# Wide value matmuls, SyncE spread, pipelined last pairs, and the softmax sum divided out in the logarithm

## The chip, the cores and the metric

One core of one Trainium2 chip. The metric is the device time of one launch in microseconds (us), taken from several runs; lower is better. Engines: TensorE (PE, its weight loads PEld), VectorE (DVE), ScalarE (ACT), GpSimd (POOL), and SyncE (SP), which here only issues transfers.

## What is computed

32 sequences of 128 tokens with 256 features, all in fp32, go through two blocks. The first is an attention of 16 heads whose scores are damped by distance, with a feed-forward part; the second is a Mamba-2 block and a cross attention of 8 heads. Cut to what the change touches:

```python
# first block, 16 heads of 16 features
scores = q @ k.T / 4
s_ = softmax(where(k_index < q_index, scores, NEG))        # strictly causal
rest = sum(s_) - cumsum(s_)                                # over the keys
effect = clip(exp(-softplus(gamma) * sqrt(rest * |i - j|)), 1e-5, 1e5)
attn = softmax(where(allow, scores * effect, NEG))
x = layer_norm(query + (attn @ v) @ Wo.T + bo)             # then feed-forward, layer_norm
# second block
h = x + mamba2(rms(x))                                     # in_proj, conv, scan over time, gate, out_proj
q, k, v = ln(h) @ Wq, enc @ Wk, enc @ Wv                   # 8 heads of 32 features
out = h + softmax(q @ k.T / sqrt(32)) @ v @ Wo
```

## The kernel before

Two sequences make a **pair**; there are 16 pairs. A pair's work is cut into named steps, and the table `AT` gives each step a slot t between 0 and 242. A **round** has 64 slots, and four pairs are in flight: while pair i has its slots 0 to 63 (first attention), pair i-1 has 64 to 127 (rest of it and feed-forward), pair i-2 has 128 to 191 (Mamba), and pair i-3 has 192 to 255 (cross attention). `run` (L303) writes out, engine by engine, the steps in slot order, in one slot the oldest pair first. So `AT` is the order written by hand in which each engine does its work; an engine never runs ahead of a step that waits, and semaphores tie the engines together. Rounds 0 to 3 and the three after the last pair has started are unrolled, the rest is a loop.

A pair's first attention has 8 **units**, each of one sequence and 4 heads, every 6 slots. A unit goes: score (PE, L1092 to L1098), max1 (DVE, L807), exp1 and take (ACT, L549, L543), scan (DVE, L812: the running sum of the exponentials, with their total in the last column), recip (DVE, L817: one over the total), dist (POOL: L454 multiplies the running sum by the distances and gammas; L457 goes over the result again and multiplies by the reciprocals), log, root, eff (ACT, L555, L559, L563: ln, exp(0.5 x), exp(-x), that is the square root and then the damping), dec (DVE, L821), max2 (DVE, L827), less2 (POOL, L443), turn (PE, transposes, L1058), exp2 (ACT, L568), av (PE, L1115: values). dec0, e0 and e1 have two buffers each, so at most two units are between dist and turn.

The query projection qp leaves q in a bank of PSUM. ScalarE writes it to q0 with every second head at zero (L532), and four transfers issued from ScalarE's own queue (L537) spread it to q0m, where each head's rows stand alone among zeros; the first scores wait for them. Behind them in ScalarE's order stands xnT (L601) of the pair two rounds older, which opens that pair's Mamba projections xbc0 to xbc2 (printed as mamba at L1025).

In av, four matmuls per unit take the 128x128 weights e1 and one head's values with a column of ones: 17 columns (L1115). The cross attention has 4 units, every 9 slots, all in the one PSUM bank `cross`: score3 (L1065, with 64 rows of a query that holds every second head at zero), max3, less3, turn3, exp3, av3 (33 columns, L1249), co. A unit starts when the one before has left the bank. k1, v1, t_h, q1, t_co and wo1 use that bank too. The profile lists an fp32 matmul as two passes: 4 matmuls are "x8".

SyncE's queue: loads of a pair's xT and cT (`load_a`, after v_proj of the pair before), cTc (`load_c`), xin (`load_x`), and the store of a finished pair.

Of the kernel before, what the change touches and what calls it, by code (L numbers as in the profile page):

```python
# [17 lines left out]

# [9 lines left out]
ALU = mybir.AluOpType  # L28
# [17 lines left out]
H1, DH1 = 8, 32  # L46
EPS = 1e-5
# [12 lines left out]
    "qp": 1, "q": 0, "kp": 2, "k": 1, "vp": 28, "v": 30, "score": 5, "max1": 7, "take": 12, "exp1": 11, "scan": 14,  # L60
    "recip": 16, "dist": 14, "log": 20, "root": 20, "eff": 21, "dec": 23, "max2": 24, "less2": 22, "turn": 27,
# [5 lines left out]
    "dt_raw": 149, "dt_pos": 155, "dt_abs": 149, "dt_exp": 150, "dt_log": 153, "sp": 156, "decay": 157,  # L67
# [25 lines left out]
def build(nc, a, out):  # L93
# [4 lines left out]
    with ctx:  # L98
# [130 lines left out]
        e3 = sb("e3", [P, 1, 4 * P])  # L229
        rz3 = sb("rz3", [P, 4])  # L230
        co = sb("co", [P, PAIR, D])
        res = co


        scores = [bank("scores0"), bank("scores1")]
# [1102 lines left out]
```

## Time and profile before

| what | value |
|---|---|
| median of 3 runs (lowest, highest) | 1583.86 us (1583.35, 1585.25) |
| the profiled execution, its own time | 1590.81 us |
| its span, first to last instruction | 1589.0 us |
| TensorE busy, granted clock over the span | 1416.8 us (89%), 0.902 |
| VectorE, ScalarE, GpSimd busy | 1170.2 (74%), 1057.4 (67%), 635.1 us (40%) |
| DMA | 53.99 MB, mean 34 GB/s |

The page's times are of one execution and of its span. Busy time is that in which an engine has an instruction under way; time in which it only waits or issues transfers isn't in it. A row "A <- B" says that A stood idle until B ended. The granted clock is a share of 2.4 GHz; in single stretches it is 1.00 or 0.50 (1.2 GHz), and a figure between is a mean over time. A row with "ACTq" or "SPq" is an engine's queue issuing a transfer. For the stretches below: the query projection of pair 15, the last, starts at 1316.8 us, and a steady round's work recurs every 89.8 us.

### The profile page before, as it was taken

The numbers are of one execution on the slowest core, as the hardware profiler recorded it, in microseconds if no ns is written. First come the engines' busy times: TensorE is split into PE (matmuls) and PEld (weight loads), VectorE is DVE, ScalarE is ACT, GpSimd is POOL, SyncE is SP. The second block draws the span as 40 slices with busy tenths as digits, with TensorE's granted clock in tenths as the row PEclk, the third lists the DMA queues.
The fourth block names the chain that finished last, engine by engine and source line by source line (L and its number), as shares of the span: only waits on it lengthen the run. The fifth ranks groups of instructions, "written<-read, shape, count | busy, mean of one in ns | idle before, by whom it ended". The sixth has DMA issues, their size and how long they took to land.

```text
span 1589.0 us, 26010 instructions
## 1 busy us (share of the span) xinstructions
PE 1416.8 (89%) x8392; PEld 1224.8 (77%) x8392; DVE 1170.2 (74%) x2161; ACT 1057.4 (67%) x2549; POOL 635.1 (40%) x514
## 2 busy tenths in 40 slices
PE   3667799999999999999999999999999999998776
PEld 2667687887878797888879797888879797877564
DVE  2847786959697886969597886959697887955531
ACT  2546657767686867768686867768686767763621
POOL 3446352535345352535345352535345352621000
PEclk8569889999999999999999999999999999999975
DMA  6001101110101000110101101110101101000000
GB/s 215 14 20 31 50 1 27 48 28 28 47 27 41 32 20 26 46 26 27 46 27 37 36 20 26 45 28 27 46 27 33 40 20 26 33 7 34 33 8 7
DMA packets 33065, 53.99 MB, mean 34 GB/s; under 512 B 5249, under 2 KB 23169, under 8 KB 30721
## 3 DMA queue, kind: packets, MB, share of 16 engines
q1 hardware_dynamic: 25216, 28.19, 5.6%
q10 hardware_dynamic: 7808, 25.30, 5.2%
q8 instruction: 21, 0.34, 0.1%
q14 instruction: 20, 0.16, 0.0%
HBM read 40.76 MB, written 4.33 MB: 28 GB/s over the span
## 4 chain that ended last, share of the span: by engine, by line
PE 62%; DVE 15%; ACT 10%; issue 7%; ACTq 3%; POOL 1%; DMA 1%; SPq 0%; DVEq 0%; POOLq 0%
PE mamba L1025 13%; PE ffn L1145 7%; PE ffn L1025 7%; PE scores L1096 5%; PE cross L1025 4%; PE attn_out L1115 4%; PE cross L1065 3%; PE mamba L1191 3%; PE turned L1058 3%; PE cross L1249 3%; ACTq L537 2%; DVE e L812 2%; ACT q L532 2%; PE cross L1058 2%; DVE xh L785 2%
## 5 line engine op out<-in xcount | busy, mean ns | idle before, releaser
L454 POOL TENSOR_TENSOR dec<-e,distg 128x512 f32<-128x512 f32 x128 | 166.9, 1304 | 444.1 <-DVE e L812 286.9
L443 POOL TENSOR_TENSOR dec<-dec,m 128x512 f32<-128x512 f32 x128 | 142.3, 1112 | 110.3 <-DVE m L827 110.3
L457 POOL TENSOR_TENSOR dec<-dec,rz 128x512 f32<-128x512 f32 x128 | 161.2, 1259 | 47.9 <-DVE rz L817 40.4
L899 DVE SCALAR_TENSOR_TENSOR acc<-mamba,convw,acc 128x254 f32<-128x254 f32 (+2 forms) x288 | 115.4, 469 | 87.5 <-ACT acc L615 87.5
L812 DVE TENSOR_TENSOR_SCAN e<-keep,e 128x516 f32<-128x516 f32 x128 | 168.3, 1315 | 0.1
L549 ACT ACTIVATE e<-scores,m 128x128 f32<-128x128 f32 x512 | 145.2, 373 | 18.5 <-DVE m L807 18.5
L1096 PEld LDWEIGHTS scores<-k,q0m 128*128 128x128 f32 x1024 | 142.5, 201 | 7.7 <-issue 0.6
L1115 PEld LDWEIGHTS attn_out<-v,e 128*128 128x128 f32 x1024 | 133.4, 199 | 16.9 <-issue 10.2
L1096 PE MATMUL scores<-k,q0m 128*128 128x128 f32 x1024 | 142.5, 285 | 0.0
L1025 PE MATMUL mamba<-xnT,win 128*128 128x256 f32 x384 | 115.2, 462 | 30.5 <-ACT xnT L601 30.0
L1115 PE MATMUL attn_out<-v,e 128*128 128x17 f32 x1024 | 132.4, 262 | 8.4 <-DVE att L835 3.9
L568 ACT ACTIVATE e<-turned 128x512 f32<-128x512 f32 x128 | 75.5, 590 | 87.4 <-PE turned L1058 87.2
L1025 PEld LDWEIGHTS mamba<-xnT,win 128*128 128x128 f32 x384 | 87.3, 234 | 47.8 <-issue 24.9
L555 ACT ACTIVATE dec<-dec,tiny_c 128x512 f32<-128x512 f32 x128 | 92.2, 721 | 45.3 <-POOL dec L457 45.3
L821 DVE SCALAR_TENSOR_TENSOR dec<-dec,sc 128x512 f32<-128x512 f32 x128 | 114.7, 896 | 7.1 <-ACT dec L563 7.0
L1058 PE MATMUL turned<-ident,dec 128*128 128x128 f32 x512 | 89.9, 304 | 30.5 <-POOL dec L443 30.5
L1145 PE MATMUL ffn<-w,hT 128*128 128x256 f32 x512 | 115.7, 379 | 0.0
L490 POOL TENSOR_TENSOR ez<-zc,ez 128x512 f32<-128x512 f32 x32 | 50.4, 1573 | 149.0 <-ACT ez L641 149.0
L807 DVE TENSOR_REDUCE m<-scores 128x4 f32<-128x512 f32 x128 | 87.1, 680 | 30.0 <-PE scores L1096 30.0
L1145 PEld LDWEIGHTS ffn<-w,hT 128*128 128x128 f32 x512 | 95.0, 190 | 11.6
L1058 PEld LDWEIGHTS turned<-ident,dec 128*128 128x128 f32 x512 | 66.8, 158 | 38.9 <-issue 32.4
L1025 PE MATMUL ffn<-bT_hi,w_hi 128*128 128x256 f32 x256 | 87.7, 343 | 6.7 <-DVE hT L854 6.7
(180 smaller groups left out, 3581.6 us busy)
## 6 DMA issues: line engine op xcount, KB each, us to landing
decay_all<-decay_d ACTq DMA_DIRECT2D x16, 1024.0 KB, 4.7
q0m<-q ACTq DMA_DIRECT2D x64, 128.0 KB, 2.4
xT<-in_xT SPq DMA_DIRECT2D x16, 256.0 KB, 2.6
cT<-in_cR SPq DMA_DIRECT2D x16, 256.0 KB, 2.9
xin<-in_x SPq DMA_DIRECT2D x16, 256.0 KB, 2.7
cTc<-in_cT SPq DMA_DIRECT2D x16, 256.0 KB, 2.6
out<-co SPq DMA_DIRECT2D x16, 256.0 KB, 2.2
win<-in_win SPq DMA_DIRECT2D x1, 1288.0 KB
```

Of the source, the lines that this page charges most:

```text
L443: V.tensor_tensor(out_, in_, m.unsqueeze(2).broadcast_to([P, 4, P]), ALU.subtract).then_inc(done.sem, 1)
L454: V.tensor_tensor(d, e0[:, u % 2, :, 0:P], heads(distg[:, u % 4, :]), ALU.mult).then_inc(distanced.sem, 1)
L457: V.tensor_tensor(d, d, rz[:, u % 2, :].unsqueeze(2).broadcast_to([P, 4, P]), ALU.mult).then_inc(normed.sem, 1)
L549: last = S.activation(e0[:, u % 2, n_, 1:P + 1], scores[u % 2][:, n_ * P:(n_ + 1) * P], ACT.Exp, bias=m1[:, u % 2, n_:n_ + 1])
L812: V.tensor_tensor_scan(e, keep[:], e, 0.0, ALU.mult, ALU.add).then_inc(cumulated.sem, 1)
L821: V.scalar_tensor_tensor(dec0[:, u % 2, :], dec0[:, u % 2, :], 1e-5, sc0[:, u % 4, :], ALU.max, ALU.mult).then_inc(decayed.sem, 1)
L899: V.scalar_tensor_tensor(o, x_[:, :, 0:P - back], convw[:, m, k:k + 1], o, ALU.mult, ALU.add).then_inc(tap_done.sem, 1)
L1025: last = M.matmul(out_, w, x_, start=(n_ == 0), stop=(n_ == len(terms) - 1))
L1058: last = M.transpose(bank_[:, n_ * P:(n_ + 1) * P], src[:, n_ * P:(n_ + 1) * P], ident[:])
L1096: last = M.matmul(scores[u % 2][:, n_ * P:(n_ + 1) * P], q0m[:, n_ // 2, 2 * j + n_ % 2, b * P:(b + 1) * P], k0[:, n_ // 2, b * P:(b + 1) ...
L1115: last = M.matmul(attn_out[:, hd * (DH0 + 1):(hd + 1) * (DH0 + 1)], e1[:, u % 2, n_ * P:(n_ + 1) * P], v0[:, b, hd, :], start=True, stop=True)
L1145: last = M.matmul(ffn[:, b * D:(b + 1) * D], hT[:, k, b * P:(b + 1) * P], w2[:, k, :], start=(k == 0), stop=(k == FM - 1))
```

## The change

- **Values.** v0 gets 5 more heads' room and v1 two, filled with ones. av's matmul takes six heads' columns from its own on (102 columns), av3's three (99). The columns beyond its own head are overwritten by later heads' matmuls or lie in gaps that nobody reads; to that end the second eight heads' outputs stand 85 columns further on.
- **Spread.** The four q0m transfers go from ScalarE's queue to SyncE's, after `load_a` and a wait for q_ready, for every pair but 0.
- **Softmax sum.** L457 is gone. The logarithm takes the reciprocal as its scale, which is one value per partition and head, so it is four instructions of 128 columns in place of one of 512.
- **Cross attention.** q1 has four variants, one per head of a group of four, each with its 32 rows among zeros, and is written in four pieces of 32 rows by 512 columns with the fixed scale; the scores read all 128 rows. ca_ln's weight and bias, before folded into wq1 and qb1 in the set-up, are applied while xh3T is copied (two instructions of 256 columns for one of 512). xh3 now shares co's buffer, so cen3 waits for the store of the pair before.
- **End.** For pairs 14 and 15 the four cross units each have a bank of their own (the two score banks, turned, attn_out, which the first attention no longer needs) and buffers of their own, at offsets given by `LAST`; k1 and v1 are projected some 25 slots before the scores.
- **Order.** `AT` is new in nearly every entry.

```diff
-    "qp": 1, "q": 0, "kp": 2, "k": 1, "vp": 28, "v": 30, "score": 5, "max1": 7, "take": 12, "exp1": 11, "scan": 14,
+    "qp": 1, "q": 3, "kp": 2, "k": 3, "vp": 21, "v": 24, "score": 5, "max1": 6, "take": 14, "exp1": 12, "scan": 14,
...
-    "cen2": 125, "x2": 128, "sq": 127, "xn": 128, "t_xn": 131, "xnT": 129, "resid": 132, "xbc0": 132, "conv0": 133,
+    "cen2": 127, "x2": 128, "sq": 130, "xn": 127, "t_xn": 132, "xnT": 131, "resid": 133, "xbc0": 133, "conv0": 134,
...
-    "k1": 188, "k1ev": 186, "v1": 190, "v1ev": 191, "mom3": 186, "rs3": 190, "cen3": 191, "t_h": 193, "xh3T": 191,
-    "q1": 194, "q1ev": 196, "score3": 201, "max3": 203, "less3": 204, "turn3": 206, "exp3": 205, "av3": 207,
+    "k1": 187, "k1ev": 190, "v1": 193, "v1ev": 194, "mom3": 186, "rs3": 186, "cen3": 189, "t_h": 195, "xh3T": 195,
+    "q1": 197, "q1ev": 198, "score3": 201, "max3": 202, "less3": 204, "turn3": 206, "exp3": 206, "av3": 208,
...
+LAST = {
+    "k1": ("score3", [-25]), "k1ev": ("score3", [-22]), "v1": ("score3", [-24]), "v1ev": ("score3", [-19]),
+    "score3": ("score3", [0, 1, 2, 3]), "max3": ("score3", [1, 2, 3, 4]), "less3": ("score3", [2, 3, 5, 7]),
+    "turn3": ("score3", [3, 5, 6, 8]), "exp3": ("score3", [4, 6, 8, 9]), "av3": ("score3", [5, 7, 9, 10]),
+    "co": ("score3", [6, 8, 10, 11]),
+}
...
+        def ends(p):
+
+            return isinstance(p, int) and p >= NP - 2
...
+        def bank3(p, v):
+            return [scores[0], scores[1], turned, attn_out][v] if ends(p) else cross
...
+        def spread_q(queue, p):
+
+            queue.wait_ge(q_ready.sem, q_ready.at(p, 1))
+            for j in range(4):
+                queue.dma_start(q0m[32 * j:32 * (j + 1), :, 2 * j:2 * j + 2, :],
+                                q0[32 * j:32 * (j + 1), :, :, :]).then_inc(q_spread.sem, 16)
...
                 load_a(i)
+                spread_q(eng, i)
...
+            V.memset(q1[:].rearrange("q c n t -> q (c n t)"), 0.0)
...
-                    pool.wait_ge(distanced.sem, distanced.at(p, u + 1))
-                    pool.wait_ge(recip1.sem, recip1.at(p, u + 1))
-                    V.tensor_tensor(d, d, rz[:, u % 2, :].unsqueeze(2).broadcast_to([P, 4, P]),
-                                    ALU.mult).then_inc(normed.sem, 1)
...
-                    act.wait_ge(normed.sem, normed.at(p, u + 1))
-                    S.activation(dec0[:, u % 2, :], dec0[:, u % 2, :], ACT.Ln, bias=tiny_c[:]).then_inc(log_d.sem, 1)
+                    act.wait_ge(distanced.sem, distanced.at(p, u + 1))
+                    act.wait_ge(recip1.sem, recip1.at(p, u + 1))
+                    for n_ in range(4):
+                        part = dec0[:, u % 2, n_ * P:(n_ + 1) * P]
+                        last = S.activation(part, part, ACT.Ln, bias=tiny_c[:], scale=rz[:, u % 2, n_:n_ + 1])
+                    last.then_inc(log_d.sem, 1)
...
-                        last = M.matmul(attn_out[:, hd * (DH0 + 1):(hd + 1) * (DH0 + 1)],
-                                        e1[:, u % 2, n_ * P:(n_ + 1) * P], v0[:, b, hd, :], start=True, stop=True)
+                        at_ = hd * (DH0 + 1) + (n_ // 2) * GAP0
+                        last = M.matmul(attn_out[:, at_:at_ + WIDE0 * (DH0 + 1)], e1[:, u % 2, n_ * P:(n_ + 1) * P],
+                                        v0[:, b, hd:hd + WIDE0, :].rearrange("q n d -> q (n d)"), start=True, stop=True)
...
+                    if ends(p):
+                        pe.wait_ge(att_ready.sem, att_ready.at(NP - 1, PAIR))
+                        if ends(p - 1):
+                            pe.wait_ge(co_ready.sem, co_ready.at(p - 1, UC))
...
+                        last = M.matmul(bank3(p, v)[:, n_ * P:(n_ + 1) * P],
+                                        q1[:, n_ // 2, 2 * jj + n_ % 2, b * P:(b + 1) * P],
+                                        k1[:, n_ // 2, b * P:(b + 1) * P], start=False, stop=n_ == 3)
```

## Rows read from the trace of the kernel before

**Rows 1.** Stretches: length, busy us of each engine, granted clock, DMA share, GB/s.

```profile
0.00:239.00 239.00, 166.88 (x903) 148.71 (x904) 155.24 (x258) 127.64 (x291) 109.85 (x99) 0.79 0.18 55
...
239.00:1406.00 1167.00, 1105.85 (x6815) 963.20 (x6815) 934.72 (x1736) 857.27 (x2083) 513.37 (x406) 0.94 0.10 32
...
1406.00:1589.00 183.00, 144.09 (x679) 112.90 (x676) 80.24 (x168) 72.54 (x176) 11.92 (x9) 0.79 0.05 18
```

**Rows 2.** All of TensorE's waits of this kind: total us, times, longest us.

```profile
PE mamba L1025 <- ACT xnT L601: 30.0, 15, 3.6
```

**Rows 3.** Timeline of ScalarE at the start of one round: start, us, line, count.

```profile
690.42 1.92 ACT L532 ACTIVATE q<-scores,qb,half 128x256 f32<-128x256 f32 x4
...
692.37 2.56 ACTq L537 DMA_DIRECT2D q0m<-q  x4
...
695.04 0.60 ACT L601 ACTIVATE xnT<-ffn 128x512 f32<-128x512 f32 x1 [2.70 <-issue]
```

**Rows 4.** Timeline of TensorE at the turn of two rounds.

```profile
605.77 5.40 PE L1025 MATMUL mamba<-xnT,win 128*128 128x256 f32 x16 [1.98 <-ACT xnT L601]
...
783.20 0.60 PE L1051 MATMUL ffn<-ident,s 128*128 128x128 f32 x4
...
786.57 3.95 PE L1025 MATMUL mamba<-xnT,win 128*128 128x256 f32 x10 [1.98 <-ACT xnT L601]
```

**Rows 5.** Timeline of VectorE, xn of the same turn.

```profile
780.34 0.62 DVE L875 TENSOR_SCALAR s<-x,ms 128x256 f32<-128x256 f32 x2 [2.88 <-ACT ms L524]
```

**Rows 6.** Timeline of SyncE's queue, and the landing time of the q0m transfers.

```profile
671.06 0.42 SPq L371 DMA_DIRECT2D cT<-in_cR  x1
...
DMA to landing us min/median/max: 2.4/2.4/8.9
```

**Rows 7.** Chain of waits, pieces of TensorE in a middle round: start, us, passes.

```profile
723.09 1.08 PE cross L1065 x8
...
747.56 0.89 PE scores L1096 x8
...
767.57 0.80 PE attn_out L1115 x8
...
768.86 3.46 PE ffn L1145 x16
```

**Rows 8.** Groups by form: line, shapes, count, busy us, mean ns of one.

```profile
L457 POOL TENSOR_TENSOR dec<-dec,rz 128x512 f32<-128x512 f32 x128 | 161.2, 1259 | 47.9 <-DVE rz L817 40.4
...
L549 ACT ACTIVATE e<-scores,m 128x128 f32<-128x128 f32 x512 | 145.2, 373 | 18.5 <-DVE m L807 18.5
...
L555 ACT ACTIVATE dec<-dec,tiny_c 128x512 f32<-128x512 f32 x128 | 92.2, 721 | 45.3 <-POOL dec L457 45.3
...
L821 DVE SCALAR_TENSOR_TENSOR dec<-dec,sc 128x512 f32<-128x512 f32 x128 | 114.7, 896 | 7.1 <-ACT dec L563 7.0
...
L419 POOL MEMSET q0m<- 128x4096 f32 x1 | 3.5, 3511 | 0.3 <-POOLq L1331 0.3
```

**Rows 9.** Two stretches in the middle of one round, as rows 1.

```profile
725.70:735.70 10.00, 8.29 (x52) 7.28 (x51) 9.97 (x16) 9.14 (x23) 7.53 (x5) 0.85 0.31 106
...
735.70:745.70 10.00, 9.74 (x69) 9.19 (x69) 10.00 (x14) 7.61 (x20) 5.44 (x4) 0.84 0.00 0
```

**Rows 10.** VectorE's line 821: ns min/median/max.

```profile
L821 DVE SCALAR_TENSOR_TENSOR dec<-dec,sc x128: 651/691/1687, 40.3 to 1405.4; 128x512 f32<-128x512 f32 x128
```

**Rows 11.** Timeline of GpSimd and VectorE, one overlap of the two.

```profile
729.92 2.02 POOL L457 TENSOR_TENSOR dec<-dec,rz 128x512 f32<-128x512 f32 x1
...
731.03 1.46 DVE L906 TENSOR_TENSOR acc<-acc,esig 128x512 f32<-128x512 f32 x1
```

**Rows 12.** The last rounds: pair 15's Mamba part; its four cross units; one unit.

```profile
1470.00:1545.74 75.74, 59.63 (x264) 45.52 (x263) 37.02 (x76) 34.85 (x84) 5.39 (x4) 0.82 0.06 22
...
1545.74:1580.14 34.40, 21.42 (x85) 16.69 (x85) 4.66 (x12) 6.95 (x20) 0.00 (x0) 0.54 0.00 0
...
1553.49:1562.37 8.88, 5.63 (x21) 4.37 (x22) 1.17 (x3) 1.74 (x5) 0.00 (x0) 0.50 0.00 0
```

More of the change, by code:

```diff
@@ L19 @@
+import math
 from contextlib import ExitStack
@@ L231, in build @@
         co = sb("co", [P, PAIR, D])
-        res = co
+        res = xh3 = co
         scores = [bank("scores0"), bank("scores1")]
@@ L324, in unit, with unit3, once3, sc3_ @@
             return u if r == 0 and 0 <= u < n else None
-        def unit3(t, name):
-            return unit(t, name, UC, US3)
+        def ends(p):
+            return isinstance(p, int) and p >= NP - 2
+        def unit3(t, name, p):
+            if ends(p) and name in LAST:
+                ref, offsets = LAST[name]
+                return offsets.index(t - AT[ref]) if t - AT[ref] in offsets else None
+            return unit(t, name, UC, US3)
+        def once3(t, name, p):
+            return unit3(t, name, p) == 0
+        def bank3(p, v):
+            return [scores[0], scores[1], turned, attn_out][v] if ends(p) else cross
+        def sc3_(p, v):
+            return sc0[:, v, :] if ends(p) else sc3[:, 0, :]
+        def e3_(p, v):
+            return (dec0 if v < 2 else e1)[:, v % 2, :] if ends(p) else e3[:, 0, :]
         def flat(t):
@@ L534, in attention @@
                     last.then_inc(q_ready.sem, 1)
-                    act.wait_ge(q_ready.sem, q_ready.at(p, 1))
-                    for j in range(4):
-                        act.dma_start(q0m[32 * j:32 * (j + 1), :, 2 * j:2 * j + 2, :],
-                                      q0[32 * j:32 * (j + 1), :, :, :]).then_inc(q_spread.sem, 16)
+                    if isinstance(p, int) and p == 0:
+                        spread_q(act, p)
                 u = unit(t, "take")
@@ L767, in set_up_biases @@
                 dve.wait_ge(set_up.sem, n[0])
-                for c in range(KC):
-                    for par in range(2):
-                        step(V.tensor_tensor(qb1[:, c, par:par + 1], cross[:, c:c + 1], half32[:, par:par + 1], ALU.mult))
                 step(V.tensor_tensor(b1[:], b1[:], cross[:, KC:KC + FM], ALU.add))
@@ L997, in _, with set_up_ffn_bias @@
             pe.wait_ge(set_up.sem, SETUP_A)
-            def set_up_query_bias():
+            def set_up_ffn_bias(lo, hi):
                 pe.wait_ge(loaded.sem, ALL_LOADED)
-                for c in range(KC):
-                    for k in range(KC):
-                        M.matmul(cross[:, c:c + 1], wq1[:, k, c * P:(c + 1) * P], lb_c[:, k:k + 1],
-                                 start=(k == 0), stop=(k == KC - 1))
-            def set_up_ffn_bias(lo, hi):
                 pe.wait_ge(set_up.sem, SETUP_TENSOR)
@@ L1058, in turn_heads @@
                     last = M.transpose(bank_[:, n_ * P:(n_ + 1) * P], src[:, n_ * P:(n_ + 1) * P], ident[:])
-                return last
-            def score(bank_, q, k, r0, nrow, b, first=True):
-                for c in range(KC):
-                    for par in range(2):
-                        n_ = 2 * c + par
-                        last = M.matmul(bank_[:, n_ * P:(n_ + 1) * P], q[r0:r0 + nrow, c, par, b * P:(b + 1) * P],
-                                        k[r0:r0 + nrow, c, b * P:(b + 1) * P], start=first,
-                                        stop=first or n_ == 3)
                 return last
@@ L1233, in cross_ @@
                         pe.wait_ge(q1_ready.sem, q1_ready.at(p, 1))
-                    else:
+                    elif not ends(p):
                         pe.wait_ge(co_ready.sem, co_ready.at(p, v))
-                    M.matmul(cross[:].rearrange("q (n k) -> q n k", n=4), ident_b[:],
+                    if ends(p) and v == 0:
+                        pe.wait_ge(k1_ready.sem, k1_ready.at(p, 1))
+                        pe.wait_ge(v1_ready.sem, v1_ready.at(p, 1))
+                    M.matmul(bank3(p, v)[:].rearrange("q (n k) -> q n k", n=4), ident_b[:],
                              padmask[:].unsqueeze(1).broadcast_to([P, 4, P]), start=True, stop=False)
-                    score(cross, q1, k1, 64 * (v % 2), 64, v // 2, first=False).then_inc(scored3.sem, 1)
-                v = unit3(t, "turn3")
+                    b, jj = divmod(v, 2)
+                    for n_ in range(4):
+                        last = M.matmul(bank3(p, v)[:, n_ * P:(n_ + 1) * P],
+                                        q1[:, n_ // 2, 2 * jj + n_ % 2, b * P:(b + 1) * P],
+                                        k1[:, n_ // 2, b * P:(b + 1) * P], start=False, stop=n_ == 3)
+                    last.then_inc(scored3.sem, 1)
+                v = unit3(t, "turn3", p)
                 if v is not None:
                     pe.wait_ge(less3.sem, less3.at(p, v + 1))
-                    turn_heads(cross, sc3[:, 0, :]).then_inc(turned3.sem, 1)
-                v = unit3(t, "av3")
+                    turn_heads(bank3(p, v), sc3_(p, v)).then_inc(turned3.sem, 1)
+                v = unit3(t, "av3", p)
                 if v is not None:
```

115 lines of the change are left out of this document (63 added, 52 removed), and 22 rows, old and new, of the table AT.

## The prediction, made before the changed kernel was seen to run

> **What bounds the kernel now.** First the profile by stretches [rows 1]: 239 us of filling up (rounds 0 to 2), 1167 us of steady rounds (3 to 15), 183 us of running empty. The 13 steady rounds take 89.8 us each. In them TensorE is busy 1105.85 of 1167 us; VectorE has 71.9, ScalarE 65.9 and GpSimd 39.5 us of work a round. TensorE is the bound, in two ways: it idles 61.15 us (4.7 a round), and its granted clock is 0.94, so 0.06 x 1167 = 70 us (5.4 a round) are lost at the lower of its two levels, 1.2 instead of 2.4 GHz. A round without either would take 79.7 us.
>
> Then TensorE's waits. The largest that comes back is that of the first Mamba projection for xnT: 30.0 us in 15 times [rows 2]. ScalarE's timeline says why: q0 is written (1.92 us), then ScalarE's own queue issues the four q0m transfers, 2.56 us, and the xnT copy stands behind them, 2.70 us idle on issue [rows 3]. TensorE idles 1.98 us each time, and the 16 passes behind it take 5.40 us [rows 4], though 16 passes of the same width take 3.46 where the clock is high [rows 7]: the clock is low after that wait.
>
> **The turn of a round.** The change takes the four issues off ScalarE and reorders the slots. I lay the new order onto the old times. t_xn starts at 783.20 [rows 4]; in the new order q1 (8 passes of 256 columns, half of 3.46 = 1.73) comes behind it and av.6 (0.80) ahead, so it could start at 782.27. Its operand is ready at 780.34 + 0.62 = 780.96 [rows 5]. It ends at about 782.7 (half of 0.89 for four passes of 128 [rows 7]). ScalarE: xnT 0.60, now ahead of q0's 1.92 [rows 3]: 785.2. SyncE waits for q_ready and issues four: 0.42 each as its own loads, or 0.64 as ScalarE's 2.56 for four; then 2.4 us until the last has landed [rows 6]: 789.3 to 790.2. TensorE meanwhile has q1 1.73, xbc0 and xbc1 3.46, turn.7 0.44: 788.3. So xnT's wait goes, and **what is late next is q0m**: score.0 waits 1.0 to 1.9 us. Before, score.0 started at 786.57 + 5.40 + 0.44 = 792.4. Saved: 2.2 to 3.1; if the low clock now falls behind the new wait, its 1.9 us (5.40 - 3.46) are not saved, and 0.3 is left. I take 2.7, the middle of the first pair, since q1 now fills TensorE ahead of xbc0. Behind SyncE's new wait stand the loads of cTc (used at slot 59) and xin (used a round later) and the store, which waits for slot 52: covered by tens of us. The loads of the next pair stay ahead of it. ScalarE's q0 write is no longer started before xnT; that is in the sum.
>
> **Wide value matmuls.** Per pair 8 units of 8 passes go from 17 to 102 columns, and 4 x 8 from 33 to 99. Eight passes of 17 columns take 0.80 us, eight of 128 take 0.89 [rows 7]: at most 8 x 0.09 = 0.7, and 4 x 0.09 = 0.4 for the others. The cross scores now read 128 rows, not 64: 1.08 to 0.89, 4 x 0.19 = 0.8 saved. Net +0.3, less what the fuller passes may do for the clock, which I count at nothing; I take +0.2. The Trainium skill speaks against this part: TensorE: Matmul & The Clock Gate, Back-to-back issue gap, has the spacing of lone matmuls grow with their columns. By it 85 columns more at 2.4 GHz are an estimated 35 ns a pass, 2.3 us a pair, and 0.9 for the cross units, 51 us over 16 pairs, which would leave the change 27 us worth of gain; the trace's 11 ns between 17 and 128 columns says that most of it is hidden, and the measurement decides.
>
> **Log, GpSimd's second pass, other pieces.** Each unit loses 1.26 us on GpSimd; ScalarE pays four 128-column logs for one of 512: 8 units x (145.2 - 92.2)/128 us = 3.3 a pair [rows 8]. xh3T in two halves: two of q0's four pieces, 0.96, for one copy of 0.60 [rows 3], +0.4; q1 in four pieces as before, 0 to +0.3; the issues -2.6. ScalarE gets about 1.2 us more of work, 67 of 89.8: no bound on average. A unit's chain from dist to dec gets shorter by 1.26 - 0.42 = 0.84.
>
> The middle of a round is tight: at 725.7 to 735.7 TensorE is idle 1.7 us at clock 0.85, and the next 10 us have 0.84, another 3.1 us; VectorE is busy 9.97 and 10.00 of 10, ScalarE 9.14 of 10 in the first [rows 9]. So I don't give the change these 4.8 us. VectorE's line 821 has a median of 691 ns [rows 10] and a mean of 896 [rows 8], which is 1.6 us a round of being held up, and an overlap shows by what: while the second pass runs from 729.92 to 731.94, line 906 takes 1.46 us [rows 11]. If the passes that go (161.2 of the page's 635.1 us of GpSimd) carry their share or a little more, 0.6 us come back. The Trainium skill has this as a lock on one SBUF port pair, held for a whole instruction (SBUF — State Buffer, section SBUF: two separate sides); that rule alone would give back each overlapped piece whole, up to 1.6 us. Here the trace agrees that one waits for the other to end. Of the eight shortened chains I let one count, 0.8, since units overlap. Taken: 0.6 + 0.8 = 1.4; bounds -3.8 (ScalarE's 3.3 + 0.4 + 0.1 of q1 all land on the path) and +4.8.
>
> **A steady round: 2.7 + 1.4 - 0.2 = 3.9 us, x 13 = 51.**
>
> **Filling up.** In round 0 two units share dec0, so each two units gain 0.84: 3.4. Rounds 1 and 2: 2 each. Against it a memset of q1, half of q0m's 3.5 us [rows 8], stands ahead of the first ScalarE work, partly beside the loads: -1.5. Together 6; bounds 0 and 12.
>
> **The end.** Pair 15's four cross units run one after another in one bank: 34.40 us, TensorE busy 21.42 at clock 0.54; one unit is 8.88 with 5.63 of TensorE [rows 12]. With four banks TensorE's work stands back to back: 4 x 5.63 + (8.88 - 5.63) = 25.8 at the low clock, 14.5 at the full one. A dense stretch of 20 us should raise it part of the way: 19, which is 15 saved; bounds 8 and 20. Ahead of it, 1470 to 1545.74, TensorE idles 16.1 us while pair 14's serial units and k1, v1 stand in pair 15's path; with these projected early and the units pipelined I take 6, bounds 0 and 16. Together 21. New waits there: k1 of pair 14 waits for att_ready of the last pair, which is long past, and xh3 for the store of the pair before; both end well before their use.
>
> **Sum.** 51 + 6 + 21 = 78. The profiled execution took 1590.81 us (span 1589.0), 7 above the median of the runs, 1583.86; 1590.8 - 78 - 7 = **1506**.
>
> **Rivals.**
> - **The wait only moves (0.21).** score.0 waits for q0m, the clock falls there as it did behind xnT, and the middle gives nothing: 0.3 - 0.2 a round, 1 + 6 + 21 = 28: 1556. For it: 1.98 us of waiting was followed by a low clock [rows 4], and 1.9 may come back. Against: TensorE is dense before it.
> - **More than forecast (0.12).** With waits gone and fuller passes the clock seldom falls: 7 of the 10.1 us a round: 91 + 27 = 118: 1466. VectorE at 10.00 of 10 speaks against.
> - **ScalarE's longer log decides the middle (0.08), slower.** Place: 725.7 to 735.7, where it is over nine tenths busy [rows 9]. If its 3.8 us a round land whole on the path and the turn gives nothing net: +49 - 27 = +22: 1606. It decides above 27/13 = 2.1 us a round.
> - **The wide passes cost their columns (0.04), slower.** 256 against 128 columns: 216 against 111 ns, 0.82 ns a column; 85 x 64 and 66 x 32 columns make 6.2 us a pair, x 16 = 99, less 78: +21, 1605. 17 against 128 columns speaks against.
>
> The forecast's case has 0.52 and its own range 1485 to 1535; 0.03 lie between. About 0.2% (3 us) is what a measurement of this kernel can tell from no change. Faster 0.52 + 0.21 + 0.12 = 0.85, same 0.03, slower 0.12. The range runs from below the third case's time to above the first rival's with a poorer end: 1460 to 1566.
>
> **What would show it.** Right: no ScalarE issue at q0 and no xbc0 wait for xnT; a wait of score.0 for q0m of 1 to 2 us; value units at 0.8 to 0.9 us; steady rounds of about 86 us; line 821's mean nearer 0.85 us; the last four units in about 19 us. Wrong: value units above 1.2 us at full clock, cb or turn waiting for a log, VectorE waiting on ScalarE in the middle, or rounds near 80 us with the clock at 1.00.

## The result and the profile after

The changed kernel takes **1452.3 us** (median of four executions, 1450.6 to 1455.2); the kernel before took 1584.6 beside it (1583.4 to 1586.0). The ratio is 0.917, interval 0.915 to 0.919: 132 us faster. Forecast were 1506 and a range from 1460, so the time lies below the range, and also below the 1466 of the rival "More than forecast". The ratios leave out executions that took over 1.5% more than the fastest of the same kernel, which happens in experiment 13 alone. The profiled execution took 1455.2 us, its span is 1453.4.

The page of the kernel after, part 1 and the granted clock of part 2:

```profile
PE 1305.7 (90%) x8384; PEld 1155.0 (79%) x8384; DVE 1120.2 (77%) x2155; ACT 1180.7 (81%) x2949; POOL 479.6 (33%) x387
...
PEclk8779999999999999999999999999999999999888
```

The stretches of the kernel after, cut at pair 3's query projection and at the end of round 15 (columns as in [rows 1]):

```profile
0.00:219.61 219.61, 154.17 (x907) 135.71 (x908) 148.72 (x256) 150.02 (x368) 83.52 (x77) 0.88 0.21 60
219.61:1296.10 1076.49, 1028.81 (x6786) 917.61 (x6785) 893.35 (x1729) 952.84 (x2393) 381.77 (x300) 0.99 0.11 35
1296.10:1453.41 157.31, 122.69 (x695) 101.66 (x693) 78.10 (x170) 77.87 (x190) 14.27 (x12) 0.89 0.06 22
```

The kernel before, cut at the same two events in place of the round numbers of [rows 1]:

```profile
0.00:242.20 242.20, 169.72 (x919) 151.06 (x920) 157.58 (x262) 130.06 (x297) 111.87 (x101) 0.80 0.18 54
242.20:1404.70 1162.50, 1101.86 (x6794) 960.14 (x6793) 931.29 (x1729) 853.68 (x2074) 511.35 (x405) 0.94 0.10 32
1404.70:1589.00 184.30, 145.23 (x684) 113.61 (x682) 81.34 (x170) 73.71 (x179) 11.92 (x9) 0.79 0.05 18
```

| us | before | after | saved | forecast |
|---|---|---|---|---|
| filling up | 242.2 | 219.6 | 22.6 | 6 |
| 13 steady rounds | 1162.5 | 1076.5 | 86.0 | 51 |
| running empty | 184.3 | 157.3 | 27.0 | 21 |
| span | 1589.0 | 1453.4 | 135.6 | 78 |

A steady round went from 89.4 to 82.8 us, 6.6 less where 3.9 were forecast. Most of the missing gain, 35 of 58 us, is there. TensorE's largest waits after (total us, times, longest us):

```profile
PE scores L1115 <- DMA q0m<-q: 33.1, 16, 11.1
PE turned L1090 <- POOL dec L478: 28.0, 16, 6.4
```

The wait of [rows 2] for xnT, 30.0 us, is down to 0.7 us. The q0m wait that the prediction put in its place is there: once 11.1 us at the start of the program, and (33.1 - 11.1)/15 = 1.5 us in each other round.

**One round along its chain.** The chain of waits of the kernel after, in one round (start, us, what):

```profile
640.07 1.94 ACT q L563 x4
642.02 0.64 SPq L390
642.66 0.06 issue
642.72 0.59 SPq L390
643.35 0.60 SPq L390
643.98 2.39 DMA q0m<-q
...
646.88 0.89 PE scores L1119 x8
...
648.88 0.87 PE attn_out L1139 x8
...
669.87 1.67 DVE acc L944
...
675.85 2.13 DVE decay_all L953
...
686.62 1.42 PE ffn L1057 x12
...
716.87 1.73 PE scores L1057 x8
```

A round has three parts. **The turn**, 640.07 to 646.49, hangs on ScalarE's q0 write, SyncE's issues (2.56 us for four) and the landing. **The middle**, about 655 to 685, runs from one VectorE piece to the next: for 29 us TensorE is not on the chain but for single pieces. **The rest**, 685 to the next turn, is TensorE, piece behind piece. One window of the middle of the kernel after, columns as before, shows the second part as a balance of the engines:

```profile
660.30:668.60 8.30, 6.32 (x40) 4.81 (x39) 8.09 (x19) 8.24 (x23) 2.32 (x2) 1.00 0.01 1
```

VectorE works 8.09 of 8.30 us and ScalarE 8.24. TensorE idles 2 us, and its granted clock is at the higher level all the same. In this window neither a wait of TensorE nor its clock sets the time.

Over a whole round the clock still counts a little. Two successive rounds of the kernel after:

```profile
385.20:467.80 82.60, 78.61 (x524) 69.96 (x523) 69.04 (x133) 73.28 (x184) 29.30 (x24) 1.00 0.11 35
467.80:551.00 83.20, 79.86 (x524) 71.18 (x523) 68.18 (x133) 73.32 (x184) 29.29 (x24) 0.98 0.11 35
```

Of the eleven rounds from 302.7 to 1213.3 us, the seven at clock 1.00 take 82.5 to 82.6 us, the four with a stretch at the lower level 83.2.

### The profile page after: what moved, and what is told of

The parts are those of the page before. It is cut to its first block, busy times and chain, and to the rows that moved or that the text cites. A ratio compares the mean times of both kernels' runs of the same rounds, so it can differ in the third digit from the quotient of the medians.

```text
span 1453.4 us, 26218 instructions
## 1 busy us (share of the span) xinstructions
PE 1305.7 (90%) x8384; PEld 1155.0 (79%) x8384; DVE 1120.2 (77%) x2155; ACT 1180.7 (81%) x2949; POOL 479.6 (33%) x387
## 4 chain that ended last, share of the span: by engine, by line
PE 58%; DVE 20%; ACT 7%; issue 7%; DMA 3%; SPq 2%; POOL 1%; DVEq 0%; ACTq 0%; POOLq 0%
PE mamba L1057 8%; PE ffn L1169 8%; PE attn_out L1139 6%; PE cross L1057 6%; PE scores L1119 5%; PE ffn L1057 4%; PE scores L1057 4%; DMA q0m<-q 3%; PE mamba L1215 3%; PE turned L1090 3%; PE cross L1290 2%; PE cross L1276 2%; ACT q L563 2%; DVE m L843 2%; DVE decay_all L953 2%
## 5 line engine op out<-in xcount | busy, mean ns | idle before, releaser
L489 POOL TENSOR_TENSOR dec<-e,distg 128x512 f32<-128x512 f32 x128 | 161.0, 1258 | 593.1 <-DVE e L848 440.1
L478 POOL TENSOR_TENSOR dec<-dec,m 128x512 f32<-128x512 f32 x128 | 160.5, 1254 | 209.1 <-DVE m L863 209.1
L587 ACT ACTIVATE dec<-dec,tiny_c,rz 128x128 f32<-128x128 f32 x512 | 212.8, 509 | 7.5 <-POOL dec L489 5.9
L1119 PEld LDWEIGHTS scores<-k,q0m 128*128 128x128 f32 x1024 | 144.1, 203 | 10.1 <-issue 4.6
L1139 PE MATMUL attn_out<-v,e 128*128 128x102 f32 x1024 | 137.4, 278 | 3.7 <-ACT e L601 3.6
L843 DVE TENSOR_REDUCE m<-scores 128x4 f32<-128x512 f32 x128 | 87.3, 682 | 29.8 <-PE scores L1119 28.5
L857 DVE SCALAR_TENSOR_TENSOR dec<-dec,sc 128x512 f32<-128x512 f32 x128 | 102.7, 802 | 9.7 <-ACT dec L596 9.6
L1090 PE MATMUL turned<-ident,dec 128*128 128x128 f32 x512 | 82.9, 287 | 28.1 <-POOL dec L478 28.0
L863 DVE TENSOR_REDUCE m<-dec 128x4 f32<-128x512 f32 x128 | 87.8, 686 | 5.5
L1057 PE MATMUL mamba<-xnT,win 128*128 128x256 f32 x384 | 88.9, 381 | 0.7 <-ACT xnT L634 0.7
L953 DVE TENSOR_TENSOR_SCAN decay_all<-decay_all,eye 128x512 f32<-128x512 f32 x64 | 85.5, 1360 | 2.7 <-DMA decay_all<-decay_d 2.7
L596 ACT ACTIVATE dec<-dec 128x512 f32<-128x512 f32 x128 | 80.7, 631 | 4.1
L592 ACT ACTIVATE dec<-dec 128x512 f32<-128x512 f32 x128 | 81.1, 633 | 2.8
```

The costliest lines, as they stand in the source:

```text
L478: V.tensor_tensor(out_, in_, m.unsqueeze(2).broadcast_to([P, 4, P]), ALU.subtract).then_inc(done.sem, 1)
L489: V.tensor_tensor(d, e0[:, u % 2, :, 0:P], heads(distg[:, u % 4, :]), ALU.mult).then_inc(distanced.sem, 1)
L587: last = S.activation(part, part, ACT.Ln, bias=tiny_c[:], scale=rz[:, u % 2, n_:n_ + 1])
L843: V.tensor_reduce(m1[:, u % 2, :], heads(scores[u % 2][:]), AX, ALU.max, negate=True).then_inc(maxed.sem, 1)
L1057: last = M.matmul(out_, w, x_, start=(n_ == 0), stop=(n_ == len(terms) - 1))
L1090: last = M.transpose(bank_[:, n_ * P:(n_ + 1) * P], src[:, n_ * P:(n_ + 1) * P], ident[:])
```

## The experiments

The differences are between medians; by the ratios, each with its interval, they come out within 5 us of these but for experiment 13. Rounds and stretches are read from one profiled execution of each kernel, which is some us off the median: by up to 4 us in the kernels made from the kernel after, by 7 in kernel 6 below. "After" is 1452.3 us. A first set undoes one part each in the kernel after; a second puts one part alone into a kernel in which all five are undone; the others put a price on one cause.

**1. Value matmuls of one head.**

```diff
-WIDE0, WIDE1 = 6, 3
+WIDE0, WIDE1 = 1, 1
```

> The changed kernel with value matmuls of one head again (17 and 33 columns), all else as changed. Theory 1, the wide passes themselves keep the granted clock up: steady rounds lose it again, clock from 1.00 to about 0.94 in them, rounds of 82.8 us go to 86 to 88, the run to about 1500 to 1520 us. Rival, the clock is up because the new order and the moved transfers removed TensorE's waits: within 5 us of the changed kernel's 1452, clock still above 0.98 in the steady rounds.

Measured: 1460.5 us, +8 (ratio to before 0.924, 0.920 to 0.928). The steady round stays at 82.8 us. The filling grows from 219.6 to 223.1 us with 24 us more at the lower level of the clock, the end from 157.3 to 160.3 with 7 more. In the steady rounds of this kernel the width is worth nothing; theory 1 falls, and the whole is 3 us more than the rival allowed.

**2. The old order of slots.**

```diff
-    "qp": 1, "q": 3, "kp": 2, "k": 3, "vp": 21, "v": 24, "score": 5, "max1": 6, "take": 14, "exp1": 12, "scan": 14,
...
+    "qp": 1, "q": 0, "kp": 2, "k": 1, "vp": 28, "v": 30, "score": 5, "max1": 7, "take": 12, "exp1": 11, "scan": 14,
```

> The changed kernel with the slot table of before. Theory 1 (wide passes hold the clock, the order matters for waits alone): 1452 plus 20 to 35 us, since ScalarE now carries more work in an order planned without it, and clock above 0.97. Rival (the order does most of it): back to 1520 us or more, with waits of TensorE in the middle of a round and clock near 0.94.

Measured: 1510.5 us, +58 (0.954, 0.951 to 0.958), 3.3 us a steady round. More than theory 1 had and less than the rival, and the largest single part; the granted clock of the steady rounds is 0.96. VectorE's busy time grows by only 1.0 us a round, (906.65 - 893.35)/13. The forecast gave the order nothing of its own outside the turn.

**3. GpSimd's second pass back, one logarithm.**

```diff
+                    pool.wait_ge(distanced.sem, distanced.at(p, u + 1))
+                    pool.wait_ge(recip1.sem, recip1.at(p, u + 1))
+                    V.tensor_tensor(d, d, rz[:, u % 2, :].unsqueeze(2).broadcast_to([P, 4, P]),
+                                    ALU.mult).then_inc(normed.sem, 1)
...
-                    for n_ in range(4):
-                        part = dec0[:, u % 2, n_ * P:(n_ + 1) * P]
-                        last = S.activation(part, part, ACT.Ln, bias=tiny_c[:], scale=rz[:, u % 2, n_:n_ + 1])
-                    last.then_inc(log_d.sem, 1)
+                    S.activation(dec0[:, u % 2, :], dec0[:, u % 2, :], ACT.Ln, bias=tiny_c[:]).then_inc(log_d.sem, 1)
```

> The changed kernel with GpSimd's second pass back and one logarithm of 512 columns. Takes 7.5 us a pair from ScalarE (by the changed kernel's 212.8 against 92.2 us) and gives GpSimd 10. Theory: the division in the logarithm was worth about 1 us a round, so 1452 plus 5 to 20 us. Rival, ScalarE, which is busy 98 of 100 in half of each round, is the bound now and the longer logarithm costs time: 1452 minus 10 to 40 us.

Measured: 1489.9 us, +38 (0.941, 0.937 to 0.945). Both theories had it smaller. The steady round grows by 2.45 us (to 85.26), and VectorE's busy time by 2.43 us a round, though its instructions are the same 1729: (924.96 - 893.35)/13. The granted clock is 1.00. The steady rounds of this kernel:

```profile
222.74:1331.10 1108.36, 1033.02 (x6787) 911.55 (x6785) 924.96 (x1729) 869.44 (x2080) 504.22 (x404) 1.00 0.11 34
```

The growth isn't on the line from which the forecast took its term. That line, 821 before and 858 here, takes less than the 102.7 us of the kernel after:

```profile
L858 DVE SCALAR_TENSOR_TENSOR dec<-dec,sc 128x512 f32<-128x512 f32 x128 | 99.5, 777 | 5.9 <-ACT dec L597 5.9
```

The scan of decay_all grows by 13.2 us, the centring of co by 11.9, the product of the gate (y<-y,ez) by 7.5, over the program.

**4. The q0m transfers back on ScalarE's queue.**

```diff
-                    spread_q(eng, i)
...
-                    if isinstance(p, int) and p == 0:
-                        spread_q(act, p)
+                    spread_q(act, p)
```

> The changed kernel with the four q0m transfers back in ScalarE's queue, right behind the q0 write. xnT now stands ahead of q0, so nobody waits for the issues but q1ev and conv. Theory (the new order already frees xnT, and ScalarE's 2.6 us matter only as work): 1452 plus 5 to 25 us. Rival (the moved issues are the main gain): plus 40 us or more. If q0m's landing bounds the first scores, the wait for it stays about 1.5 us a round in both.

Measured: 1476.8 us, +24 (0.933, 0.929 to 0.937). ScalarE's timeline shows who stands behind the issues now that xnT goes ahead of them:

```profile
647.44 0.60 ACT L631 ACTIVATE xnT<-ffn 128x512 f32<-128x512 f32 x1 [0.29 <-PE ffn L1080]
647.93 1.93 ACT L561 ACTIVATE q<-scores,qb,half 128x256 f32<-128x256 f32 x4
649.89 2.57 ACTq L390 DMA_DIRECT2D q0m<-q  x4
652.50 2.39 ACT L735 ACTIVATE q<-cross 32x512 f32<-32x512 f32 x4 [2.64 <-issue]
```

The theory's 5 to 25 us hold. q0m is as late as in the kernel after (TensorE waits 31.3 us for it, 33.1 after). What is late is the ScalarE work behind: q1 here, and what follows it.

**5. The cross units of the end one after another.** No pair gets banks and buffers of its own.

```diff
-            return isinstance(p, int) and p >= NP - 2
+            return False
```

> The changed kernel with the last two pairs' cross attention in one bank, one unit after another, as all other pairs have it. By the prediction 15 us of the end are the four units of the last pair and 6 the pair before: 1452 plus 21, bounds 8 and 36; steady rounds unchanged at 82.8 us. Rival, the order shortened the end and not the banks: plus less than 8.

Measured: 1485.5 us, +33 (0.936, 0.933 to 0.940), all of it in the running empty (157.3 to 190.7), with the steady round at 82.7. It is more than the 21 expected, within the bounds.

**6. All five parts undone.** Edits 1 to 5 together. Left of the change are q1's variants, ca_ln applied in xh3T's copy and the shared buffer.

> The changed kernel with all five parts undone: narrow passes, transfers in ScalarE's queue, GpSimd's second pass, serial end, the slot table of before. What is left of the change is the cross query with four variants, the LayerNorm scale in the xh3T copy and the shared buffer of xh3. If these are worth little, as I predicted (-0.8 us a pair from 128 rows, +0.4 from xh3T), it takes 1575 to 1585 us. A rival that the leftovers matter would show at 1565 or under.

Measured: 1587.8 us (1.002, 1.000 to 1.004). That is 3 us above the expected range: the rest is worth nothing that can be told. This kernel is the base of experiments 7, 8, 13 and 14. Its profiled execution was its shortest, 1580.4 us, so a steady round of 89.1 us may be up to 0.6 too low for the median.

**7. The new order alone.** Edit 2 taken out of kernel 6.

> All parts undone but the slot table, which is the new one. The order undone from the changed kernel cost 58 us. Theory, the parts help one another (the new order was made for ScalarE's and SyncE's new work): alone it gains less, 10 to 40 us against the kernel with all parts off. Rival, the parts add up: 58 us.

Measured: 1554.1 us, -34 against the base (0.980, 0.976 to 0.983), within the theory's 10 to 40; steady round 89.1 to 87.1.

**8. The wide value matmuls alone.** Edit 1 taken out of kernel 6.

> All parts undone but the wide value passes. From the changed kernel the narrow ones cost 8 us. Where TensorE's waits are those of before, the clock has more to lose: theory 1, the wide passes raise the granted clock from about 0.90 and gain 15 to 40 us; rival, they do only what they did there, 5 to 10 us, with the clock up by 0.01.

Measured: 1573.1 us, -15 against the base (0.993, 0.990 to 0.996), at the lower edge of theory 1. The steady rounds of the base:

```profile
235.08:1393.00 1157.92, 1076.93 (x6783) 953.28 (x6782) 932.80 (x1729) 860.50 (x2080) 508.03 (x403) 0.95 0.11 32
```

and those of the kernel with the wide matmuls alone:

```profile
236.64:1391.60 1154.96, 1051.23 (x6783) 922.87 (x6782) 939.67 (x1729) 861.01 (x2080) 511.25 (x403) 0.98 0.11 32
```

The time at the lower clock falls from 9.45 to 2.89 us a round, and TensorE's busy time by (1076.93 - 1051.23)/13 = 2.0 us. The round gains 0.23 between these two executions. They lie 4.5 us apart where the medians lie 15 apart, so the true gain may be up to 1 us a round. Either way most of the clock that was won went into TensorE's idle time.

**9. A GpSimd pass that nobody waits for.** Added to the kernel after, behind `dist`, 352 columns wide. It writes a buffer of its own and reads two that nobody writes any more, distg and gam2:

```diff
+                    pool.wait_ge(idled.sem, idled.at(p, u))
+                    part = idle[:, 0:352].rearrange("q (n k) -> q n k", n=4)
+                    V.tensor_tensor(part, heads(distg[:, u % 4, :])[:, :, 0:88], gam2[:, 0:4].unsqueeze(2).broadcast_to([P, 4, 88]), ALU.mult).then_inc(idled.sem, 1)
```

> The changed kernel with an extra GpSimd pass of 352 columns (69% of the 512 of the pass that the change removed) behind each dist, reading and writing buffers that nobody waits for. The dependencies between the engines and ScalarE's work stay as changed. With the real pass back and the short logarithm the kernel took 1490, 38 more, and VectorE's busy time grew by 2.4 us a round, as the round did. Theory A, what the second pass costs is VectorE held up by GpSimd's reads and writes: plus 15 to 30 us, VectorE's busy time up by 1 to 2 us a round. Theory B, it costs because it stands in the unit's chain: within 5 us of 1452.

Measured: 1487.7 us, +35 (0.939, 0.934 to 0.943). Groups by form of this kernel (count, busy us, mean ns):

```profile
L495 POOL TENSOR_TENSOR idle<-distg,gam 128x352 f32<-128x352 f32 x128 | 135.3, 1057 | 0.0
...
L863 DVE SCALAR_TENSOR_TENSOR dec<-dec,sc 128x512 f32<-128x512 f32 x128 | 112.3, 878 | 7.9 <-ACT dec L602 7.8
...
L959 DVE TENSOR_TENSOR_SCAN decay_all<-decay_all,eye 128x512 f32<-128x512 f32 x64 | 92.8, 1472 | 2.9 <-DMA decay_all<-decay_d 2.9
...
L827 DVE TENSOR_SCALAR co<-h,mv,rs 128x256 f32<-128x256 f32 x32 | 28.1, 918 | 0.6 <-ACT rs L561 0.6
```

and the same three VectorE groups of the kernel after:

```profile
L857 DVE SCALAR_TENSOR_TENSOR dec<-dec,sc 128x512 f32<-128x512 f32 x128 | 102.7, 802 | 9.7 <-ACT dec L596 9.6
...
L953 DVE TENSOR_TENSOR_SCAN decay_all<-decay_all,eye 128x512 f32<-128x512 f32 x64 | 85.5, 1360 | 2.7 <-DMA decay_all<-decay_d 2.7
...
L821 DVE TENSOR_SCALAR co<-h,mv,rs 128x256 f32<-128x256 f32 x32 | 21.7, 719 | 0.6 <-ACT rs L555 0.6
```

A pass without a reader costs nearly as much as the real one, more than theory A had, and theory B falls. The three lines alone lengthen by 9.6 + 7.3 + 6.4 = 23.3 us over the program; VectorE's steady busy time grows by 1.98 us a round, the round by 2.15.

The pass also stands in GpSimd's queue ahead of less2, for which TensorE's transposes wait. These waits in the steady rounds, of the kernel after, of experiment 3 and of this one:

```profile
PE turned L1090 <- POOL dec L478: 3.6, 7, 0.5
...
PE turned L1091 <- POOL dec L479: 25.9, 37, 1.0
...
PE turned L1096 <- POOL dec L481: 14.5, 36, 0.7
```

They grow by 22.3 and 10.9 us, where the 13 rounds grow by 31.9 and 27.9. In the chain that ended last GpSimd has 1% of the span in the kernel after, 9% in experiment 3 and 7% here. So two ways remain open by which such a pass costs time: it holds up VectorE, or it holds up GpSimd's own next piece.

**10. One logarithm, the division left out.** The four logarithms of the kernel after become one of 512 columns without a scale; the output lacks the softmax division of the distance.

```diff
-                    for n_ in range(4):
-                        part = dec0[:, u % 2, n_ * P:(n_ + 1) * P]
-                        last = S.activation(part, part, ACT.Ln, bias=tiny_c[:], scale=rz[:, u % 2, n_:n_ + 1])
-                    last.then_inc(log_d.sem, 1)
+                    S.activation(dec0[:, u % 2, :], dec0[:, u % 2, :], ACT.Ln, bias=tiny_c[:]).then_inc(log_d.sem, 1)
```

> The changed kernel with one logarithm of 512 columns without the scale, so the division by the softmax sum is left out. ScalarE's work falls by some 7 us a pair (212.8 to 92.2 us in all), GpSimd stays as changed. If the longer logarithm is on the path in the middle of the round, where ScalarE is busy 98 of 100: 1452 minus 20 to 60 us. If VectorE is what bounds that part: minus 0 to 10.

Measured: 1452.9 us, 0 (0.917, 0.912 to 0.921). ScalarE has 6.8 us a round less to do, and the steady rounds take 1074.72 in place of 1076.49:

```profile
215.18:1289.90 1074.72, 1026.87 (x6787) 916.48 (x6785) 893.28 (x1729) 864.78 (x2081) 381.84 (x300) 0.99 0.11 35
```

So ScalarE, 8.24 of 8.30 us busy in the window above, was not the bound there; the condition "VectorE is what bounds that part" gave 0 to 10 us, and it holds.

**11. q0 written one slot earlier.**

```diff
-    "qp": 1, "q": 3,
+    "qp": 1, "q": 2,
```

> The changed kernel with ScalarE's q0 write at slot 2 in place of 3, so it stands behind sq and ahead of xh3T and xnT. The chain of the changed kernel goes from the q0 write over SyncE's four issues (2.56 us) and the last landing (2.4) into the first scores, with 1.3 us of waiting a round. Theory (that path bounds the turn of the round): q0m lands about 2 us earlier, q1 starts 0.5 to 1 us later, the wait is gone, and the run is 5 to 15 us shorter. Rival (q1 and the Mamba projections are then as late as q0m was): within 3 us.

Measured: **1441.4 us**, -11 (0.909, 0.904 to 0.913). TensorE's waits of this kernel:

```profile
PE scores L1115 <- DMA q0m<-q: 13.7, 2, 10.2
...
PE cross L1057 <- ACT xh3T L731: 9.9, 14, 1.1
```

The q0m wait is gone but for the first and one other; 0.7 us of it a round comes back as the wait for xh3T, which now stands behind q0 on ScalarE. The theory holds. It is the fastest kernel here that computes everything.

**12. Five clips shortened.** The clips of the sigmoids cover 8 columns only, so most of the clipping is left out; only VectorE's work gets less, and ScalarE's logarithms behind the clips can start earlier.

```diff
-                        V.tensor_scalar(esig[:, 2 * lo:2 * hi, :], esig[:, 2 * lo:2 * hi, :], SIG_MAX, None, ALU.min).then_inc(eclip.sem, 1)
+                        V.tensor_scalar(esig[:, 2 * lo:2 * lo + 1, 0:8], esig[:, 2 * lo:2 * lo + 1, 0:8], SIG_MAX, None, ALU.min).then_inc(eclip.sem, 1)
...
-                        V.tensor_scalar(ez[:, b, :], ez[:, b, :], SIG_MAX, None, ALU.min).then_inc(z_clip.sem, 1)
+                        V.tensor_scalar(ez[:, b, 0:8], ez[:, b, 0:8], SIG_MAX, None, ALU.min).then_inc(z_clip.sem, 1)
```

> The changed kernel in which the five clips of a pair's sigmoids (VectorE, 410 ns each) cover 8 columns only, so most of that clipping is left out: about 0.25 us less of VectorE each, 1.3 us a round, nearly all in the part of a round where VectorE has no gap. Theory (the middle of a round takes what VectorE's work there takes): rounds of 82.8 go to about 81.5, the run to 1430 to 1442. Rival (TensorE bounds the round throughout): within 4 us of 1452.

Measured: 1440.5 us, -12 (0.912, 0.910 to 0.914). VectorE does (893.35 - 881.05)/13 = 0.95 us a round less, and the round is 0.82 shorter. Part of that is clock. All rounds here are alike:

```profile
382.00:463.90 81.90, 78.28 (x523) 69.77 (x522) 67.82 (x133) 73.13 (x184) 29.09 (x24) 1.00 0.11 35
```

Against the 82.5 to 82.6 us of the rounds at clock 1.00 in the kernel after it is 0.6 us for 0.95. ScalarE's 6.8 us did nothing of the kind.

**13. The spread on SyncE alone, in the old order.** Edit 4 taken out of kernel 6.

> All parts undone but the transfers' move to SyncE, so with the slot table of before, in which xnT stands right behind the q0 write on ScalarE. This is the step of my prediction by itself: xnT no longer waits 2.6 us for the issues, TensorE's wait for it (2.0 us a round) goes, and q0m's landing is no later than before: against the kernel with all parts off (1588, rounds of 89.1) minus 1.5 to 3.5 us a round, 20 to 50 us in all. Rival (what is won at the turn is lost in the middle, where VectorE sets the time): less than 10 us.

Measured: 1545.4 us, from executions that lie far apart (1523.6 to 1552.9); the ratio, 0.971 (0.964 to 0.978), is without the two longest. Against the base that is 42 us by the medians, 49 by the ratios, as the theory has it. The profiled execution, 1547.5 us, is one of these two. The wait for xnT is gone, and the mean steady round is 86.7 us, 2.3 less, but this mean hides two kinds of rounds. Two in succession:

```profile
584.80:673.90 89.10, 84.70 (x524) 75.69 (x523) 72.02 (x133) 66.45 (x160) 39.52 (x32) 0.92 0.10 32
673.90:758.90 85.00, 81.36 (x525) 72.24 (x524) 71.79 (x133) 66.34 (x160) 38.73 (x32) 0.96 0.11 34
```

With the same work on VectorE and ScalarE a round takes 85.0 us at clock 0.96 and 89.1 at 0.92. Of the 12 rounds before the last, 5 are of the long kind, 6 take 84.8 to 85.0 us and one 85.9. Without its 5 long rounds this execution would be some 20 us shorter, an estimate from these rows; the fastest, 1523.6 us, of which there is no trace, is 24 us shorter. In this kernel the clock goes with the time.

**14. The change of the logarithm alone, in the old order.** Edit 3 taken out of kernel 6.

> All parts undone but the division in the logarithm, GpSimd's second pass gone. If the pass costs by holding up VectorE, as the idle pass showed (35 us), it is worth as much here: VectorE's busy time down by 2 us or more a round, rounds of 89.1 to 86 to 87, minus 25 to 45 us. Rival, that in the old order the longer logarithm on ScalarE eats it: minus 0 to 15.

Measured: 1586.1 us (1.004, 1.002 to 1.006), within 3 us of the base. VectorE's busy time falls by (932.80 - 899.37)/13 = 2.6 us a round as in 3, yet the round is 89.9 us, not shorter. The theory falls; the rival's 0 to 15 us holds by the medians. TensorE now waits 31.7 us in the cross units for ScalarE to subtract the maximum from the scores (less3, ahead of the transposes), against 15.7 in the base; its wait for xnT stays, at 34.8 us against 35.4.

## Why the prediction was right, and where it failed

**Right in kind.** ScalarE's issues at q0 and the wait for xnT are gone. score.0 waits 1.3 us for q0m in the round shown and 1.5 on average (forecast: 1.0 to 1.9), with 0.64 us an issue, the dearer of the two rates. The turn was taken at 2.7 us a round, for the spread and the order in it; the spread alone gave 2.3 on average, in rounds that gained either 4 us or none (experiment 13), so that the closeness is in part luck. Eight value passes take 0.87 us in the chain (0.80 to 0.89 forecast), and eight cross scores of 128 rows 0.89.

**The sum of lost clock and idle time.** The first part took all 10.1 us a round of idle time and low clock as what could be won, with 79.7 us as the floor, since TensorE was the bound. "So I don't give the change these 4.8 us" saw the bound of the middle, VectorE at 10.00 of 10, but the rival "More than forecast" was still sized as a share of the 10.1, and what less work on VectorE would bring was not asked. That rival's mark came: in the kernel after, 1.6 us a round remain at the lower clock where 10.2 stood. How much of the gain it causes is not settled. Experiment 8 takes 6.6 us a round off the time at the lower clock, 3.3 in the prediction's way of counting, and gains 0.2 us, at most 1. In the kernel after a round with a low stretch is 0.6 us longer; in experiment 13 the two kinds of rounds differ by 4.1.

**The term "Taken: 0.6 + 0.8 = 1.4", for the pass that goes; measured 2.45.** This is **the step that failed**, with the order below. The 0.6 was read from one line, 821, by its mean against its median. With the real pass back (experiment 3) that line grows by nothing, 99.5 against 102.7 us, and three others carry the growth; with the idle pass (experiment 9) it grows by 9.6 us, 0.6 a round, a third of the whole. VectorE's whole busy time grows by 2.43 and 1.98 us a round, and the round by 2.45 and 2.15. Not every line grows: the maxima of the scores take 87.3 to 87.4 us in these kernels and in the kernel after, and the clips of the first sigmoids 19.6 to 19.7. What the 0.8 for the shortened chain was worth alone is not known, since the idle pass is narrower than the real one and also delays less2. That the passes cost time because they hold up VectorE is likely, by experiments 3, 9 and 12, and not shown: GpSimd's own queue grew on the path as well. The Trainium skill's rule (SBUF — State Buffer, section SBUF: two separate sides) would by itself have given back up to 1.6 us of line 821; the runs agree that VectorE's work takes longer beside GpSimd's, but on other lines.

**The new order, given nothing outside the turn; measured 2.0 alone and 3.3 in the kernel after.** The order was laid onto the old times for the turn only; the middle was left as it was. These figures can't be added up: undone one by one, order, pass and spread cost 3.3 + 2.45 + 1.8 = 7.5 us a round, and put in alone they gain 2.0 - 0.9 + 2.3 = 3.4, against 6.6 measured.

**The parts help each other.** Undone one by one from the kernel after they cost 8 + 58 + 38 + 24 + 33 = 161 us, against the 135 between it and the base; put in alone, the first four gain 15 + 34 + 2 + 42 = 93. The extreme is the logarithm: nothing in the old order, 38 us in the new one, though VectorE gets the same 2.4 to 2.6 us a round back in both. So VectorE's time alone does not say what the pass costs. The waits of experiment 14 point to ScalarE as the one that takes the gain there, which is the rival **"ScalarE's longer log decides the middle"**: it may be true of the old order, where one short logarithm without the pass was not run, and it is false of the new one.

**ScalarE's logs, mis-sized, without harm.** Priced at 3.3 us a pair from the exp line; the busy time of the lines grew by (212.8 - 92.2)/16 = 7.5, since a 128-column logarithm with a scale per partition averages 509 ns where the exp has 373 [rows 8]. The group after:

```profile
L587 ACT ACTIVATE dec<-dec,tiny_c,rz 128x128 f32<-128x128 f32 x512 | 212.8, 509 | 7.5 <-POOL dec L489 5.9
```

Experiment 10 says that it is worth 0. "Over nine tenths busy" [rows 9] was no evidence of a bound.

**Wide matmuls.** They were put at a cost of 0.2 us a round; measured are 0.0 undone and a gain of 0.2 alone, or up to 1 (experiment 8). What they are worth in the kernel after, 8 us, is in the filling and the end, with their low clock; "which I count at nothing" was off by that. The rival "The wide passes cost their columns" fell. The Trainium skill's rule on the spacing of lone matmuls (TensorE: Matmul & The Clock Gate, Back-to-back issue gap) would have cost an estimated 51 us by its formula, and an estimated 30 us by the floor that its table has for up to 64 columns, which the prediction left out. No run shows either: 17 to 102 columns moved a pass from 100 to 109 ns.

**The end, 21 forecast, 27 in the stretch, 33 when undone.** The four units were put at 19 us. They take 13.0, in the window that holds them:

```profile
1433.71:1446.71 13.00, 12.19 (x84) 11.13 (x84) 4.66 (x12) 6.53 (x20) 0.00 (x0) 0.87 0.01 1
```

TensorE idles 0.8 us, and the clock, 0.54 in [rows 12], is 0.87. The mechanism is the forecast's. Both parts of it were sized too low: the clock came back nearly whole where it was given part of the way, and of the 8.88 - 5.63 = 3.25 us that stood as idle time in the sum 0.8 are left, so that even the 14.5 us "at the full" clock lie above the 13.0. For the 6 of pair 15's Mamba part 27.0 - (34.4 - 13.0) = 5.6 are left.

**The filling, 6 forecast, 22.6 measured**, is the part that stays open. Undoing one part costs 3.5 us there for the widths, 3.1 for the pass and 4.4 for the order, and nothing for the other two; the kernel of experiment 5, which has the same rounds 0 to 2, differs by 1.6 us, so part of each may be scatter. With all five parts undone the filling takes 235.1 us, 7.1 less than before, so that some of the 22.6 may lie in the rest of the change, or in the execution that was profiled. It is unresolved which wait of rounds 0 to 2 was the dear one.

**Also open.** Experiment 9 does not separate contention from GpSimd's queue, and its pass was 352 columns wide, not 512. Which entries of the slot table carry the 58 us was not tried but for the one of experiment 11.

## What to carry to other kernels

Before summing idle time and low clock of the busiest engine, cut a period along the chain of waits: in the part where another engine carries it, the first engine's waits and clock are worth little, and 1 us of the carrying engine's work was worth 0.6 to 0.9 here (experiment 12). Then look at single rounds, not their mean: rounds of the same work with more and with less time at the lower clock lay 0.6 us apart in the kernel after and 4.1 in experiment 13. What a removed pass is worth can't be read from one line of another engine; take that engine's whole busy time in a kernel with the pass and in one without. A part that is worth nothing alone was worth 38 us beside a new order, so a part is judged from both kernels.

## What was not expected of the hardware

- A GpSimd pass of 1.06 us, whose result nobody reads and whose inputs nobody writes, came with 0.23 us more of VectorE's busy time for each of the 128 passes (1150.1 against 1120.2 us over the program), spread over lines of several kinds, while the reductions and the clips of the first sigmoids kept their time.
- The kernel with the wide value matmuls spends a third of the base's time at the lower of TensorE's levels in the steady rounds (2.9 against 9.5 us a round), with the same matmuls in number and only their moving columns changed; the time followed by 0.2 us a round, at most 1.
- In experiment 13 rounds of the same work took either 85.0 or 89.1 us, at a granted clock of 0.96 or 0.92, in turns without a fixed order, within one execution.
- A 128-column logarithm with scale and bias per partition took 509 ns on average, an exp of the same size with a bias 382 in the same kernel.
